# Top-k search rounds of a vision tower's routing: written out, with a count shared between VectorE and ScalarE

## The edit

The 32 rounds of VectorE and the 16 of stage 2 on ScalarE and TensorE are written out, with constant table columns and constant semaphore values. VectorE counts the second threshold over the first 640 columns only (`SHARED_AT`). ScalarE takes the other 384 with a second `Sign` (against base + 2 size - 0.5, a new column of `search_steps`), and leaves its sums of signs as they are. TensorE adds three float32r matmuls of four columns into one of two PSUM banks by turns: the constants (192 for the second threshold, 512 for the third), the signs times `image_minus_half`, and VectorE's counts times `image_sum`. The three operands lie in one 128 x 12 float32r tile `numbers`, set up from `blank` before the first round.

```diff
+        SHARED_AT = 5 * HALF // 8
+        reached_too = sb("reached_too", [P, 2 * HALF - SHARED_AT], BF16)
-        UNROLL = 4
...
-        count = sb("count", [P, 3])
-        signs = sb("signs", [P, 1])
-        half_width = sb("half_width", [P, 1])
+        blank = sb("blank", [P, 12])
+        numbers = sb("numbers", [P, 12], F32R)
+        count, signs, offset = (numbers[:, n:n + 4] for n in (0, 4, 8))
+        image_sum = sb("image_sum", [P, P], F32R)
+        image_minus_half = sb("image_minus_half", [P, P], F32R)
...
+        tallies = [sums, turn[2]]
...
-            pool.memset(half_width[:], HALF / 2).then_inc(masks_made, 1)
+            pool.memset(blank[:], 0.0).then_inc(masks_made, 1)
+            pool.wait_ge(masks_made, 5)
+            pool.memset(blank[:, 9:10], (HALF - SHARED_AT) / 2)
+            pool.memset(blank[:, 10:11], HALF / 2).then_inc(masks_made, 1)
...
             def sum_halves(n):
+                tally = tallies[n % 2][:, 0:4]
+                if n == 0:
+                    pe.wait_ge(numbers_made, 1)
+                if n >= 2:
+                    pe.wait_ge(judged, n - 1)
+                pe.matmul(tally, image_sum[:], offset, start=True, stop=False)
+                pe.wait_ge(counted_too, n + 1)
+                pe.matmul(tally, image_minus_half[:], signs, start=False, stop=False)
                 pe.wait_ge(counted, n + 1)
-                pe.wait_ge(counted_too, n + 1)
-                pe.matmul(sums[:, 0:3], same_image[:], count[:], start=True, stop=True).then_inc(summed, 1)
+                pe.matmul(tally, image_sum[:], count, start=False, stop=True).then_inc(summed, 1)
...
-            with pe.Fori(0, STAGE // UNROLL) as i:
-                for n in range(UNROLL):
-                    sum_halves(STAGE + i * UNROLL + n)
+            for n in range(STAGE, 2 * STAGE):
+                sum_halves(n)
...
                 act.wait_ge(tried_made, n + search + 1)
-                act.activation(reached_too[:], word[:], ACT.Sign, scale=-1.0, bias=tried[:, 4:5],
-                               accum_out=signs[:]).then_inc(signs_summed, 1)
-                act.wait_ge(signs_summed, n + 1)
-                act.activation(count[:, 2:3], signs[:], ACT.Identity, scale=-0.5,
-                               bias=half_width[:]).then_inc(counted_too, 1)
+                if n == 0:
+                    act.wait_ge(numbers_made, 1)
+                with nc.allow_low_precision(reason="whole numbers up to 1024"):
+                    act.activation(reached_too[:, 0:HALF], word[:], ACT.Sign, scale=-1.0, bias=tried[:, 4:5],
+                                   accum_out=signs[:, 2:3])
+                    act.activation(reached_too[:, HALF:], word[:, SHARED_AT:], ACT.Sign, scale=-1.0,
+                                   bias=tried[:, 3:4], accum_out=signs[:, 1:2]).then_inc(counted_too, 1)
...
+            act.activation(image_sum[:], same_image[:], ACT.Copy)
+            act.activation(image_minus_half[:], same_image[:], ACT.Copy, scale=-0.5)
+            act.activation(numbers[:], blank[:], ACT.Copy).then_inc(numbers_made, 1)
...
             for search in (2, 3):
-                with act.Fori(0, ROUNDS // UNROLL) as i:
-                    for n in range(UNROLL):
-                        count_too(search * ROUNDS + i * UNROLL + n, search)
+                for n in range(ROUNDS):
+                    count_too(search * ROUNDS + n, search)
...
                 def try_three(search, r):
-                    for m in range(2):
-                        last = dve.tensor_scalar(reached[m], word[:], tried[:, 1 + m:2 + m], 0.0, ALU.is_ge, ALU.add,
-                                                 accum_out=count[:, m:m + 1])
-                    last.then_inc(counted, 1)
-                    nxt = slice(at + 6, at + 11) if isinstance(at, int) else bass.ds(at + 6, 5)
+                    if n == 0:
+                        dve.wait_ge(numbers_made, 1)
+                    with nc.allow_low_precision(reason="whole numbers up to 1024"):
+                        for m, cols in enumerate((HALF, SHARED_AT)):
+                            last = dve.tensor_scalar(reached[m][:, 0:cols], word[:, 0:cols], tried[:, 1 + m:2 + m],
+                                                     0.0, ALU.is_ge, ALU.add, accum_out=count[:, m:m + 1])
+                        last.then_inc(counted, 1)
...
-                    dve.tensor_scalar(passed[:], sums[:, 0:3], float(s.k_in), 0.0, ALU.is_ge, ALU.add,
+                    dve.tensor_scalar(passed[:], tallies[n % 2][:, 0:3], float(s.k_in), 0.0, ALU.is_ge, ALU.add,
                                       accum_out=found[:]).then_inc(judged, 1)
...
-                    size = slice(at + 5, at + 6) if isinstance(at, int) else bass.ds(at + 5, 1)
...
-                with dve.Fori(0, ROUNDS // UNROLL) as i:
-                    for m in range(UNROLL):
-                        try_three(search, i * UNROLL + m)
+                for r in range(ROUNDS):
+                    try_three(search, r)
...
-    rounds = np.stack([0 * size, size, 2 * size, 3 * size, 3 * size - 0.5, size], axis=1)
+    rounds = np.stack([0 * size, size, 2 * size, 2 * size - 0.5, 3 * size - 0.5, size], axis=1)
```

More of the change, by code:

```diff
@@ L901, in route @@
         reached = [chosen_t[:].bitcast(BF16)[:, n * HALF:(n + 1) * HALF] for n in range(2)]
-        reached_too = sb("reached_too", [P, HALF], BF16)
+        SHARED_AT = 5 * HALF // 8
+        reached_too = sb("reached_too", [P, 2 * HALF - SHARED_AT], BF16)
         EARLY = 3 * GROUP
-        UNROLL = 4
         h2_early = sb("h2_early", [s.tile, EARLY, 2 * D])
@@ L947, in route @@
         acts_turned, wide_made, chosen = sem("acts_turned"), sem("wide_made"), sem("chosen")
-        words_made, tried_made, signs_summed, counted, counted_too = sem("words_made"), sem("tried_made"), sem("signs_summed"), sem("counted"), sem("counted_too")
+        words_made, tried_made, numbers_made, counted, counted_too = sem("words_made"), sem("tried_made"), sem("numbers_made"), sem("counted"), sem("counted_too")
         summed, ahead_made, judged = sem("summed"), sem("ahead_made"), sem("judged")
@@ L1027, in _ @@
                     last.then_inc(acts_turned, 1)
-            pe.wait_ge(masks_made, 6)
+            pe.wait_ge(masks_made, 7)
             def turn_table(f):
@@ L1159, in copy_table @@
                                prod[f % 4][:].rearrange("p (e j) -> p e j", e=4), ACT.Copy).then_inc(copied, 1)
-            act.wait_ge(masks_made, 6)
+            act.wait_ge(masks_made, 7)
+            act.activation(image_sum[:], same_image[:], ACT.Copy)
+            act.activation(image_minus_half[:], same_image[:], ACT.Copy, scale=-0.5)
+            act.activation(numbers[:], blank[:], ACT.Copy).then_inc(numbers_made, 1)
             act.activation(both_halves[:], same_image[:, 0:B], ACT.Copy)
@@ L1222, in try_three @@
                     n, at = search * ROUNDS + r, 6 * r
-                    for m in range(2):
-                        last = dve.tensor_scalar(reached[m], word[:], tried[:, 1 + m:2 + m], 0.0, ALU.is_ge, ALU.add,
-                                                 accum_out=count[:, m:m + 1])
-                    last.then_inc(counted, 1)
-                    nxt = slice(at + 6, at + 11) if isinstance(at, int) else bass.ds(at + 6, 5)
-                    dve.tensor_scalar(ahead[:], steps[:, nxt], tried[:, 0:1], None, ALU.add).then_inc(ahead_made, 1)
+                    if n == 0:
[5 more added lines that the diff above has]
+                        last.then_inc(counted, 1)
+                    dve.tensor_scalar(ahead[:], steps[:, at + 6:at + 11], tried[:, 0:1], None,
+                                      ALU.add).then_inc(ahead_made, 1)
                     dve.wait_ge(summed, n + 1)
-                    dve.tensor_scalar(passed[:], sums[:, 0:3], float(s.k_in), 0.0, ALU.is_ge, ALU.add,
+                    dve.tensor_scalar(passed[:], tallies[n % 2][:, 0:3], float(s.k_in), 0.0, ALU.is_ge, ALU.add,
                                       accum_out=found[:]).then_inc(judged, 1)
@@ L1233, in try_three @@
                     dve.wait_ge(judged, n + 1)
-                    size = slice(at + 5, at + 6) if isinstance(at, int) else bass.ds(at + 5, 1)
-                    dve.scalar_tensor_tensor(tried[:], found[:].to_broadcast([P, 5]), steps[:, size], ahead[:],
-                                             ALU.mult, ALU.add).then_inc(tried_made, 1)
+                    dve.scalar_tensor_tensor(tried[:], found[:].to_broadcast([P, 5]), steps[:, at + 5:at + 6],
+                                             ahead[:], ALU.mult, ALU.add).then_inc(tried_made, 1)
                     dve.wait_ge(tried_made, n + search + 2)
-                with dve.Fori(0, ROUNDS // UNROLL) as i:
-                    for m in range(UNROLL):
-                        try_three(search, i * UNROLL + m)
+                for r in range(ROUNDS):
+                    try_three(search, r)
```

## The kernel as it stood

| | |
|---|---|
| median of 3 runs | 1721.93 us (1718.42 to 1723.77) |
| the profiled execution | 1720.63 us, span 1718.9 us |
| busy, whole span | PE 1517.9 us (88%), DVE 1029.5 (60%), ACT 871.5 (51%), POOL 110.8 (6%) |

### Profiler output for the unedited kernel

How to read it: one execution, slowest core, us unless ns; L and a number is a source line. 1 busy time by engine, 2 the same in 40 slices (tenths; PEclk the granted TensorE clock), 3 DMA queues, 4 the chain that set the end, 5 groups by cost and what they waited for, 6 DMA issues and landing times. The chain is left out here.

```text
span 1718.9 us, 32368 instructions
## 1 busy us (share of the span) xinstructions
PE 1517.9 (88%) x10035; PEld 1457.8 (85%) x10035; DVE 1029.5 (60%) x2479; ACT 871.5 (51%) x3121; POOL 110.8 (6%) x240
## 2 busy tenths in 40 slices
PE   5899999999999999999999999999999986572143
PEld 5899999999999999999999999999999985421122
DVE  6755555555555555555555555555555435727776
ACT  3455555555555555555555555555555545502310
POOL 0000000000000000000000000000000000000000
PEclk9999999999999999999999999999999996585568
DMA  8211111111111111111111111111100002683018
GB/s 198 71 43 43 42 41 41 41 41 41 41 41 41 41 41 41 41 41 41 41 41 41 41 41 41 41 41 41 41 9 10 10 10 99 194 183 106 0 46 254
DMA packets 74484, 99.36 MB, mean 58 GB/s; under 512 B 16592, under 2 KB 60624, under 8 KB 73424
## 3 DMA queue, kind: packets, MB, share of 16 engines
q1 hardware_dynamic: 72160, 96.91, 19.7%
q10 hardware_dynamic: 2288, 2.00, 0.6%
HBM read 73.17 MB, written 25.69 MB: 58 GB/s over the span
## 5 line engine op out<-in xcount | busy, mean ns | idle before, releaser
L613 ACT ACTIVATE ffn<-ffn 128x196 f32<-128x196 f32 x1024 | 329.3, 322 | 236.5 <-PE ffn L504 236.0
L504 PE MATMUL ffn<-x_t_hi,pat_w_hi 128*128 128x392 f32 x1024 | 360.3, 352 | 1.7 <-DVE x_t_lo L772 1.7
L504 PE MATMUL ffn<-x_t_hi,pat_w_lo 128*128 128x392 f32 x1024 | 348.4, 340 | 0.0
L504 PE MATMUL ffn<-x_t_lo,pat_w_hi 128*128 128x392 f32 x1024 | 348.0, 340 | 0.0
L435 PE MATMUL gen<-qkvu_w_hi,h_t_hi 128*98 128x256 f32 x768 | 216.0, 281 | 1.6 <-ACT q_t L571 1.2
L435 PE MATMUL gen<-qkvu_w_hi,h_t_lo 128*98 128x256 f32 x768 | 215.7, 281 | 0.0
L435 PE MATMUL gen<-qkvu_w_lo,h_t_hi 128*98 128x256 f32 x768 | 215.5, 281 | 0.0
L504 PEld LDWEIGHTS ffn<-x_t_hi,pat_w_hi 128*128 128x128 f32 x1024 | 192.8, 188 | 2.0 <-DVE x_t_lo L772 2.0
L613 ACT ACTIVATION_READ_ACCUMULATOR ffn<-ffn 128x1 f32 x1024 | 193.9, 189 | 0.0
L504 PEld LDWEIGHTS ffn<-x_t_lo,pat_w_hi 128*128 128x128 f32 x1024 | 193.7, 189 | 0.0
L504 PEld LDWEIGHTS ffn<-x_t_hi,pat_w_lo 128*128 128x128 f32 x1024 | 192.6, 188 | 0.0
(11 more groups left out here) (190 smaller groups left out, 2829.5 us busy)
## 6 DMA issues: line engine op xcount, KB each, us to landing
raw<-in_x_dram SPq DMA_DIRECT2D x752, 56.0 KB, 2.0
h_dram<-h SPq DMA_DIRECT2D x128, 98.0 KB
process_nat<-ocess_input_weights_dram SPq DMA_DIRECT2D x8, 1024.0 KB, 4.8
process_t<-h_dram SPq DMA_DIRECT2D x4, 1568.0 KB
out_dram<-process_t SPq DMA_DIRECT2D x8, 784.0 KB
h_early<-h_dram SPq DMA_DIRECT2D x3, 1568.0 KB
out_dram<-h_early SPq DMA_DIRECT2D x6, 784.0 KB
pat_nat<-_ffn_input_patterns_dram SPq DMA_DIRECT2D x1, 2048.0 KB, 16.2
```

Source lines behind the costliest of these rows:

```text
L504: last = pe.matmul(fb[f % FFN_BANKS][:, 0:T2], a[:, d, f * P:(f + 1) * P], b[:, d, :], start=n == 0, stop=n == 3 * s.halves - 1)
L613: last = act.activation(cols, cols, ACT.Gelu, accum_out=gelu_sum[:, par, at:at + 1])
```

## Forecast, written ahead of the run

VectorE was taken to carry the search rounds, a closed chain of waits repeated 32 times. Savings of 12.7 + 7.4 + 5.7 + 3.2 = 29.0 us gave a median of 1693 us, range 1686 to 1703.

## Timing with the edit

| | before | after |
|---|---|---|
| median | 1722.45 us (4 runs, 1718.42 to 1723.77) | 1694.45 us (4 runs, 1691.63 to 1696.04) |
| span of the profiled execution | 1718.9 us | 1692.2 us |
| one round, first count to first count | 3.82 us | 3.08 to 3.10 us |

A forecast was written before the change was run, and what follows sets the result against it.

The forecast's parts named there:

- float32r: TensorE's sum in each search round: one matmul pass in place of two, 7.4 us saved, bounds nothing to 10 us.
- Second count: VectorE's second count in each round, over 640 of 1024 columns: 0.398 us less a round, 12.7 us saved.
- near tie: ScalarE's second Sign over 384 columns: TensorE free at 2.16 us, called by VectorE at 2.14, so costed at nothing.
- rival 1: ScalarE ends last: second Sign starts only behind the accumulator read, 0.15 us a round, 5 us: 1698 us; chance 0.14.
- The bound's row: Upper bound for the one-pass matmul: 10 us saved at 276 ns, from L1024, called the routing's shortest kind.
- the some 3 us: TensorE loading the counts' weights ahead, during the signs' matmul: sum some 3 us lower, not counted on.
- Register arithmetic: VectorE's gap between `passed` and `tried`: 0.24 us a round falls to 0.06, 5.7 us saved, bounds 0 and 6.6.
- 0.1 us named as a sign: Sign of a right forecast: in each round `tried` starts within 0.1 us of `passed`'s accumulator read.
- Loops and fetch: VectorE's idle time at loop turns, entries and exits, 3.6 us in 12 places: 3.2 us saved by writing out.
- rival 3: VectorE's written-out code must be fetched: one stop a round costs 42 us, 1735 us; chance 0.03.
- Cover: Stage 1's table copies (1.06 us) behind the Signs, process-table loads and preparation fit in waiting time: free.
- The clock: TensorE's granted clock rises in stage 1, shortening the last matmul: 1.3 us less, 1692 us; chance 0.66 together with the forecast.

## Afterwards

### Why the prediction was right

**What bounds.** The rounds are a closed chain and what left it left the span: 26.8 us of terms, 26.7 of span. The medians fell by 28.0, nearer to the 29.0 forecast, but the 1.2 us between is within the scatter of executions and no merit. The writing out gave its terms alone and took them back undone. Float32r gave its term alone; undone it cost 0.39 us a round and not 0.21, for the reason shown there. The second count, the largest term, was not run alone: it rests on the durations of the two counts, and on 128 columns more costing the round all of their 0.133 us.

**Second count.** It was priced at 0.398 us a round from a shorter instruction of the same kind, and measured 0.400.

**ScalarE.** It was counted as costing nothing, as a near tie with VectorE (2.16 against 2.14). Its second Sign took 599 ns (613 forecast), and the first activation's accumulator read overlapped it as the earlier trace rows had it, so rival 1 fell. The tie was real: a step of 128 columns either way costs time.

**float32r.** "0.59 - 0.36" was too large by 0.02: a four-column matmul that has waited takes 0.37 us, and one pass less gave 0.21. (The bound's row, L1024 at 276 ns, is not quite the routing's shortest kind; L1091 takes 274. Nothing hangs on it.) The sentence on the Trainium skill's page "TensorE: Matmul & The Clock Gate", Part 2, can be answered now. In the changed kernel the weights of the counts' matmul start with it, after its wait (1574.06), and with 768 columns they do so though TensorE stood idle for 0.20 us before (1577.16). So nothing is loaded ahead of the wait, the some 3 us that this would have been worth did not come, and the row decided. Where nothing is waited for, the trace agrees with the page: with the signs last, the second weights start at 1579.03, 0.17 us after the first matmul did and inside it (1578.86 + 0.38), and the second matmul takes 0.35 us.

**Register arithmetic: the term that was mis-sized.** "I take 0.06 left" was 0.11, so `tried` just missed the 0.1 us named as a sign, and a round takes 3.085 us in place of 3.02. The pair that I took for comparison, L1254 and L1255, has one wait; `tried` has two, and with one it falls to 0.04. Nor was "0.24 each" right: it is an average over 30 gaps of 0.22 and two longer ones. So of 0.22 us, 0.11 went with the loop's register work and 0.07 were the second wait, which the change leaves in. Of the 0.11 the queue shows one operation of 65 ns; writing out makes the table address and the values waited for constant together, and what each is worth was not tested apart.

**Loops and fetch.** 3.2 us were forecast, 3.1 measured. VectorE's written-out rounds show no stall (0.03 us before each first count), which is rival 3's end. This agrees with the Trainium skill, "Runtime: NRT & Kernel Launch", section "Instruction fetch mechanics", by which a crossing between blocks of straight code is mostly hidden.

**Cover.** The table copies stayed inside the round. In stage 1:

```profile
1438.81 0.19 ACT L1166 ACTIVATION_READ_ACCUMULATOR reached_too<-word,tried 128x1 fp32r x1
1438.90 1.06 ACT L1172 ACTIVATE process_t<-rp 128x512 f32<-128x512 f32 x2
...
1440.26 1.15 ACT L1164 ACTIVATE reached_too<-word,tried 128x1024 bf16<-128x1024 int16 x1 [0.29 <-DVE tried L1254]
```

They end at 1439.96 and ScalarE then stands 0.29 us for `tried`. The loads of the process table and the preparation cost nothing either: TensorE's transposes have no idle time before them, and VectorE starts behind the tower after 2.19 us, as before. The clock did not rise: 0.50 in both stages.

### What to carry to other kernels

In a loop of small dependent steps over several engines, write the links of one turn down from the time line; each is worth its length times the turns. What one engine hands over should be finished where another's work covers it, even at the price of more matmuls. When two engines share a count, look for the tie by moving the split both ways, since the chain of waits names only one of two branches that end together. Before an instruction on such a chain count the waits: a loop's register work cost 0.11 us here, a second wait 0.07, a loop turn 0.4 to 0.5. And look at the single gaps before dividing a sum by its count.

### What the runs showed of the hardware that was not expected

- Two waits ahead of one VectorE instruction left 0.11 us after an accumulator read, one wait 0.04, both with constant values.
- At a granted clock of 0.50, a matmul of four columns queued behind another with nothing to wait for costs 0.21 us, a float32 pass and a float32r matmul alike; one that has to wait first costs 0.41 to the start of VectorE's next instruction.
- In the kernels with VectorE's loops, two rounds of the last search stand 0.35 and 0.11 us longer before `tried`, at the same places in three kernels and in none that is written out. The cause is open.
